# A fused four-layer kernel on eight cores: rotated queries and keys fed to the feature matmuls in three parts, and another order of the work

## The chip, the cores and the metric

One Trainium2 chip, eight cores, all running the same program. Core b computes batch entry b (1024 rows of 128 channels) by itself; nothing is exchanged. The metric is the device time in microseconds of the slowest core, taken over whole runs.

## What is computed

Four residual layers on x, each of the form x + layernorm(f(layernorm(x))). The lines that matter here are those of the first one, an attention with rotated heads and random features:

```python
qkv = x @ w_qkv.T                       # 16 heads of 8 channels
q, k = apply_rope(q, k)                 # re = t1*cos - t2*sin ; im = t1*sin + t2*cos
q_phi = sorf_phi(q, signs, scales, 32)  # exp(W q - |q|^2 / 2) / sqrt(32)
k_phi = sorf_phi(k, signs, scales, 32)  # W: three sign flips and Hadamard transforms
S = einsum('chlm,chld->chmd', k_phi, v); sum_k = sum(k_phi, axis=2)
numer = einsum('chlm,chmd->chld', q_phi, S)
denom = maximum(einsum('chlm,chm->chl', q_phi, sum_k), 1e-6)
return (numer / denom) @ w_out.T
```

The second layer is a gate times a squared relu of mixed neighbouring rows, the third a linear recurrence over the rows (a scan), the fourth a mixture of 8 experts (top 2) with a shared expert: silu(x Wg) * (x Wu), weighed, times Wd.

## The kernel before

Everything is written out by hand: each engine has one list of calls (PE, ACT, DVE, POOL, SP), and semaphores tie them together. The 1024 rows are 8 tiles of 128. Stage A (the attention's projections and features) runs over two halves of four tiles (argument a = 0, 1); the rest of A and stages B, C and R (router) run over four chunks of two tiles (c = 0 to 3); stage X (experts) runs over three blocks of 2, 4 and 2 tiles, with 14 slices of hidden units (k) in each. An engine takes its calls strictly in the order of its list, so a call that waits holds up all behind it.

Stage A per half: four transposes (L511), ScalarE copies the result to xta (L516), PE projects values (L538), keys and queries (L530), and keys and queries a second time with the channels of each pair swapped (L523, `a_swapped_pe`). The position of w is 0 for queries and 1 for keys. DVE multiplies the plain projection by cosines (L551) and the swapped one by sines (L559), and a third operation from SBUF to SBUF adds the two (L565, `a_rope_dve`). ScalarE squares the swapped projection (L544). The feature matmuls (L582 for keys, L642 for queries) then have two parts, the rotated sum and the squares; `feat` holds their weights, 32 rows for each group of four heads, and four groups g stand in four groups of 32 rows. Half of `feat` is loaded (`halves`, 256 KB), the rest is computed by the calls named sorf (L409 to L436). Then exponentials (L590, L649), the state (L603, L607), and per chunk the quotient: `a_heads_pe` (L665), a reciprocal (L673) and a product (L676), then the output projection (L685).

Chunk 0 is driven through A, B, C and R as fast as it goes: r_transpose(0) (L402), a copy to xh (L873), then the first expert matmul (L990). From there PE works through 84 groups of three matmuls (L990, L991, L993: gate or up projection of one slice) and 42 down projections (L1029), with what is left of chunks 1 to 3 between them. `keep_clock_pe` (L280) is a pair of matmuls on zeros, put in places where PE would otherwise idle. GpSimd (POOL) computes inverse roots (L379), the exponentials of the router (L910), the low parts of the split expert weights (`split_lo_pool`, L489, eight pieces of 440 columns) and the weighing of the routed slices (L1016).

The bank of PSUM that each step writes is given by hand in the tables BANK_A and BANK; `take` makes PE wait until the last reader of the bank is through. The slices' own banks are 4, 5 and 6 in rotation. The code of the steps that the change touches:

## Time and profile before

| | before |
|---|---|
| device time, three runs | 159.48 us median (158.94, 160.05) |
| span of the profiled execution (slowest core) | 140.3 us |
| PE busy | 129.5 us (92%) |
| DVE busy | 89.5 us (64%) |
| ACT busy | 64.4 us (46%) |
| POOL busy | 83.6 us (60%) |
| chain that ended last: PE, DVE, ACT, DMA | 68%, 13%, 5%, 5% |
| DMA moved | 6.17 MB, nearly all before 25 us |

The span is the time from the first to the last instruction in the profile. The device time holds about 19 us more, which lies around the span. A row of the timeline gives start, duration, engine, line, operation, output and input, and in brackets how long the engine idled before it and what it waited for. PE's rows overlap: a matmul's duration contains its latency, and what PE takes for it is the distance to the next start.

### The profile page before, as it was taken

How to read it: one execution, taken by the hardware profiler on the slowest of the kernel's cores; microseconds unless marked ns; L12 is line 12 of the kernel's file. 1: busy time of each engine (PE TensorE's matmuls, PEld its weight loads, DVE VectorE, ACT ScalarE, POOL GpSimd, SP SyncE). 2: the span in 40 equal slices, each digit the busy share in tenths (PEclk: the TensorE clock that was granted, in tenths of full speed). 3: DMA queues.
4: the chain of work that ended last, by engine and by line, in shares of the span. 5: the costliest groups of instructions: out<-in, count | busy, mean ns of one | idle time of the engine just before them, and what ended most of it. 6: DMA issues, size and time to landing. Idle time of an engine off the chain costs nothing.

```text
span 140.3 us, 2768 instructions; the slowest of 8 cores (139.5 to 140.3 us)
## 1 busy us (share of the span) xinstructions
PE 129.5 (92%) x960; PEld 95.2 (68%) x960; DVE 89.5 (64%) x310; ACT 64.4 (46%) x193; POOL 83.6 (60%) x123
## 2 busy tenths in 40 slices
PE   6999799999979879899999999999999999999950
PEld 2346299654346738699999887867676677899930
DVE  2466991059979997979977637881938535742331
ACT  4013449960663665486576322335172423454320
POOL 0615600483583598746499697806889775239761
PEclk9999999999999999999999999999999999999999
DMA  6699991000000000000000000000000001000012
GB/s 85 172 253 390 312 311 46 5 0 2 5 0 7 2 0 0 0 0 2 5 0 0 0 0 5 0 0 2 0 0 2 0 5 37 0 0 0 0 37 75
DMA packets 2717, 6.17 MB, mean 44 GB/s; under 512 B 272, under 2 KB 1296, under 8 KB 2704
## 3 DMA queue, kind: packets, MB, share of 16 engines
q1 hardware_dynamic: 2704, 6.01, 14.7%
q8 instruction: 7, 0.11, 0.3%
q14 instruction: 6, 0.05, 0.1%
HBM read 5.49 MB, written 0.52 MB: 43 GB/s over the span
## 4 chain that ended last, share of the span: by engine, by line
PE 68%; DVE 13%; ACT 5%; DMA 5%; issue 3%; POOL 2%; SPq 1%; POOLq 1%; DVEq 0%; ACTq 0%
PE bank L1029 17%; PE bank L990 10%; PE bank L993 9%; PE bank L991 9%; DMA xres<-x 5%; PE bank L582 3%; PE bank L642 3%; DVE den L673 2%; ACT qphi L649 2%; PE bank L665 2%; DVE xres L395 2%; PE bank L1043 1%; PE bank L842 1%; PE bank L603 1%; PE bank L607 1%
## 5 line engine op out<-in xcount | busy, mean ns | idle before, releaser
L1016 POOL TENSOR_TENSOR kphi<-kphi,wu_st 128x256 f32<-128x256 f32 (+1 forms) x33 | 29.6, 921 | 12.5 <-ACT wu_st L956 10.0
L1007 DVE TENSOR_TENSOR kphi<-bank,wg_st 128x256 f32<-128x256 f32 (+3 forms) x42 | 21.2, 510 | 17.4 <-PE bank L993 9.7
L999 ACT ACTIVATE wg_st<-bank 128x256 f32<-128x256 f32 (+3 forms) x42 | 19.0, 455 | 25.5 <-PE bank L993 22.5
L1029 PE MATMUL bank<-kphi,wd_sb 128*128 128x256 f32 (+3 forms) x84 | 29.7, 450 | 0.0
L990 PE MATMUL bank<-xh,wu_lo 128*128 128x256 f32 (+3 forms) x42 | 18.3, 435 | 0.0
L990 PE MATMUL bank<-xh,wg_lo 128*128 128x256 f32 (+3 forms) x42 | 17.7, 422 | 0.0
L1029 PEld LDWEIGHTS bank<-kphi,wd_sb 128*128 128x128 f32 (+1 forms) x84 | 14.4, 189 | 2.1 <-issue 0.5
L910 POOL TENSOR_TENSOR ew<-euler,ew 128x16 f32<-128x16 f32 x4 | 11.6, 2908 | 4.4 <-DVE ew L903 4.4
L993 PE MATMUL bank<-xl,wg_hi 128*128 128x256 f32 (+3 forms) x42 | 13.5, 321 | 0.0
L991 PE MATMUL bank<-xh,wg_hi 128*128 128x256 f32 (+3 forms) x42 | 13.4, 319 | 0.0
L991 PE MATMUL bank<-xh,wu_hi 128*128 128x256 f32 (+3 forms) x42 | 13.4, 319 | 0.0
L993 PE MATMUL bank<-xl,wu_hi 128*128 128x256 f32 (+3 forms) x42 | 13.4, 319 | 0.0
L323 ACT ACTIVATE yb<-bank 128x128 f32<-128x128 f32 x24 | 6.4, 278 | 9.4 <-PE bank L685 4.1
L489 POOL TENSOR_TENSOR wg_lo<-wg_st,wg_hi 128x440 fp32r<-128x440 f32 x4 | 4.4, 1118 | 9.5 <-ACT wg_hi L483 9.5
L991 PEld LDWEIGHTS bank<-xh,wu_hi 128*128 128x128 f32 (+1 forms) x42 | 7.9, 187 | 2.0 <-issue 1.5
L990 PEld LDWEIGHTS bank<-xh,wu_lo 128*128 128x128 f32 (+1 forms) x42 | 7.9, 187 | 1.9 <-issue 1.2
L990 PEld LDWEIGHTS bank<-xh,wg_lo 128*128 128x128 f32 (+1 forms) x42 | 7.9, 187 | 1.8 <-issue 0.7
L991 PEld LDWEIGHTS bank<-xh,wg_hi 128*128 128x128 f32 (+1 forms) x42 | 7.9, 187 | 1.6 <-issue 1.2
L993 PEld LDWEIGHTS bank<-xl,wg_hi 128*128 128x128 f32 (+1 forms) x42 | 7.8, 186 | 0.7
L993 PEld LDWEIGHTS bank<-xl,wu_hi 128*128 128x128 f32 (+1 forms) x42 | 7.8, 186 | 0.7
L673 DVE RECIPROCAL den<-bank 128x256 f32<-128x256 f32 x4 | 7.0, 1748 | 0.1
L280 PE MATMUL bank<-zeros 128*128 128x512 bf16 x22 | 6.3, 402 | 0.2 <-DVE xta L676 0.2
(183 smaller groups left out, 287.1 us busy)
## 6 DMA issues: line engine op xcount, KB each, us to landing
cos_sin<-rope SPq DMA_DIRECT2D x2, 512.0 KB, 8.6
wd_sb<-wd SPq DMA_DIRECT2D x1, 896.0 KB, 15.1
wg_st<-wg SPq DMA_DIRECT2D x1, 880.0 KB, 11.3
wu_st<-wu SPq DMA_DIRECT2D x1, 880.0 KB, 13.7
xres<-x SPq DMA_DIRECT2D x4, 128.0 KB, 4.5
out<-xres SPq DMA_DIRECT2D x4, 128.0 KB, 1.7
wqkv_sb<-wqkv SPq DMA_DIRECT2D x1, 320.0 KB, 6.7
mats_sb<-mats SPq DMA_DIRECT2D x1, 320.0 KB, 9.1
```

Source lines behind the costliest of these rows:

```text
L280: pe.matmul(banks[k][:, :], zeros[:, 0:P], zeros[:, :], start=True, stop=True)
L323: ins = act.activation(yb[:, i, :], y(i), ACT.Square, scale=D ** -0.5, accum_out=ln.mv[:, i, 1:2])
L489: pool.tensor_tensor(lo[:, s], st[:, s], hi[:, s].bitcast(F32), ALU.subtract).then_inc(s_lo[n], 1)
L673: dve.reciprocal(den[:, :], banks[BANK["dn", c]][:, 0:WC]).then_inc(a_den, 1)
L910: pool.tensor_tensor(ew[:, s, :], euler[:, :].rearrange("p (t e) -> p t e", t=TC), ew[:, s, :], ALU.pow).then_inc(r_exp, 1)
L990: pe.matmul(y, lo[:, c], xh[:, x_cols(b)], start=True, stop=False)
L991: pe.matmul(y, hi[:, c], xh[:, x_cols(b)], start=False, stop=False)
L993: pe.matmul(y, hi[:, c], xl[:, x_cols(b)], start=False, stop=True).then_inc(x_u if up else x_g, 1)
L999: act.activation(sil[0:m, n % SIL_RING, 0:x_wide(b)], banks[hidden_bank(b, k, 0)][0:m, 0:x_wide(b)], ACT.Silu).then_inc(x_sil, 1)
L1007: dve.tensor_tensor(gc[0:m, n % GU_RING, 0:x_wide(b)], banks[hidden_bank(b, k, 1)][0:m, 0:x_wide(b)], sil[0:m, n % SIL_RING, 0:x_wide(b)], ...
L1016: pool.tensor_tensor(z, z, cw[:, x_cols(b)], ALU.mult).then_inc(x_gc, 1)
L1029: pe.matmul(banks[Y_BANK][:, 0:x_wide(b)], wd_sb[0:m, j, :], gc[0:m, n % GU_RING, 0:x_wide(b)], start=(k == 0), stop=(k == NJ - 1)).then_i ...
```

## The change

- The swapped projections (L523, four of 512 columns) and the rotated sums (L565, four of 128x512) are gone. The sign-flipped sine table multiplies the plain projection instead, and the swap of the channels of a pair is moved into the weights: `feat` has three parts, COS, SIN and SQ (squares), and each feature matmul runs over all three. `a_keys_pe` and `a_queries_pe` take the part as an argument, and each part waits only for its own input.
- `feat`'s SQ part is computed by one ScalarE operation (`own_halves_act`), so `halves` (256 KB) isn't loaded, and wqkv is 192 KB, not 320 KB. The sorf calls compute two versions (two operations for one at two places); the last is one operation of 128x256, not two of 64x256.
- The pieces of the weight split come in the order 3, 0, 1, 2, and an expert matmul waits only for the pieces that it reads. A first silu and the router's copy to cw wait for all pieces of the one weight whose memory they write over.
- The list of every engine is ordered anew, and the tables of banks are new. The number of `keep_clock_pe` calls is the same (11). `silu_table_act` is gone; both programs have two table loads of ScalarE, at the start and ahead of the first silu.

The core of the diff:

```diff
-W_LIN, W_SWAP, W_V = (0, 2), (1, 3), 4
+W_LIN, W_V = (0, 1), 2
...
-        def a_swapped_pe(pe, a, w):
-            k = BANK_A["swap", a, w]
...
-            act.wait_ge(a_swap[w], a + 1)
-            act.activation(block_a(lsq[:, w, 1, :], a), banks[BANK_A["swap", a, w]][:, :], ACT.Square).then_inc(a_sq[w], 1)
+            act.wait_ge(a_lin[w], a + 1)
+            act.activation(block_a(parts[:, w, SQ, :], a), banks[BANK_A["lin", a, w]][:, :], ACT.Square).then_inc(a_sq[w], 1)
...
-        def a_rope_dve(dve, a, w):
-            dve.wait_ge(a_cos[w], a + 1)
-            dve.wait_ge(a_sin[w], a + 1)
-            dve.tensor_tensor(block_a(lsq[:, w, 0, :], a), rot[:, w, :], swp[:, w, :], ALU.add).then_inc(a_rope[w], 1)
+            dve.tensor_tensor(block_a(parts[:, w, COS, :], a), banks[BANK_A["lin", a, w]][:, :],
+                              block_a(cos_sin[:, 0, :], a), ALU.mult).then_inc(a_cos[w], 1)
...
+            dve.tensor_tensor(block_a(parts[:, w, SIN, :], a), banks[BANK_A["lin", a, w]][:, :],
+                              block_a(cos_sin[:, 1, :], a), ALU.mult).then_inc(a_sin[w], 1)
...
+        def part_ready(pe, a, w, part):
+
+            if part == SQ:
+                after(pe, s_half_own, 1)
+                after(pe, a_sq[w], a + 1)
+            else:
+                after(pe, s_sorf_v, 4)
+                after(pe, (a_cos if part == COS else a_sin)[w], a + 1)
...
             for q, i in enumerate(tiles_a(a)):
-                for part in range(2):
-                    for g in range(NG):
-                        r, k, f = slice(g * GR, (g + 1) * GR), g // 2, g % 2
-                        ins = pe.matmul(tile(banks[BANK["kf", a, g]], q), tile(lsq[r, KEYS, part, :], i),
-                                        feat[r, k if part == 0 else 1 - k, f * P:(f + 1) * P],
-                                        start=(part == 0), stop=(part == 1))
...
+                for g in range(NG):
+                    r = slice(g * GR, (g + 1) * GR)
+                    ins = pe.matmul(tile(banks[BANK["kf", a, g]], q), tile(parts[r, KEYS, part, :], i), feat[r, part, :],
+                                    start=(part == SQ and q == 0), stop=(part == SIN), skip_group_check=True)
...
+        SPLIT_ORDER = (3, 0, 1, 2)
...
-            after(pe, s_lo[up], 4)
+            after(pe, s_lo[up], 1 + max(SPLIT_ORDER.index(q // SPLIT) for q in (j * P, j * P + m - 1)))
...
-            sp.dma_start(feat[:, :, :], halves).then_inc(l_feat, 16)
...
             c_transpose_pe(pe, 1)
-            r_transpose_pe(pe, 0)
-            c_in_pe(pe, 1)
-            c_skip_pe(pe, 1)
             x_hidden_pe(pe, 0, 0, 0)
```

What the new order does is seen in the instructions of each engine. First PE in stage A, from the first half's transposes (L511 before, L522 after) on; L530 or L534 is the plain projection, L523 the swapped one, L582 or L586 the keys' features. Before:

```order
L511 MATMUL bank<-cst,xn 128x128 [waits in_a_done,s_sorf_v]
L511 MATMUL bank<-cst,xn 128x128 [waits in_a_done] x3
L523 MATMUL bank<-xta,wqkv_sb 128x512
L530 MATMUL bank<-xta,wqkv_sb 128x512 [waits a_v,a_xt]
L523 MATMUL bank<-xta,wqkv_sb 128x512
L582 MATMUL bank<-feat,lsq 128x128 [waits a_cosk,a_sqk,a_cosq,a_ropek,s_sorf_v]
L582 MATMUL bank<-feat,lsq 128x128 x31
```

and now:

```order
L522 MATMUL bank<-cst,xn 128x128 [waits in_a_done] x4
L586 MATMUL bank<-feat,parts 128x128 [waits s_sorf_v,a_sqk,s_half_own]
L586 MATMUL bank<-feat,parts 128x128 x15
L534 MATMUL bank<-xta,wqkv_sb 128x512 [waits s_sorf_v,a_xt]
L586 MATMUL bank<-feat,parts 128x128 [waits a_cosk,s_sorf_v]
L586 MATMUL bank<-feat,parts 128x128 x15
L586 MATMUL bank<-feat,parts 128x128 [waits a_sink]
L586 MATMUL bank<-feat,parts 128x128 x15
```

The squares' part now stands ahead of the second half's projection, and 48 feature matmuls take the place of 32.

Second, DVE ahead of the router's input of chunk 0 (xn<-...in_r_r). The rows in between are the recurrence's input of chunk 1 (xn<-...in_c_r), the statistics of B's output of chunk 2 (out_b_st), and chunk 0's residual. Before:

```order
L332 SCALAR_TENSOR_TENSOR xn,cov<-xres,in_c_mv,bank 128x128 x2
L336 TENSOR_SCALAR known<-need 128x2
L338 TENSOR_SCALAR cov<-cov 128x2
L387 TENSOR_SCALAR xn<-xres,in_c_mv,in_c_r 128x128 x2
L763 SCALAR_TENSOR_TENSOR yb<-rgate,bank 128x256
L346 SCALAR_TENSOR_TENSOR cov<-out_c_r,cov 128x2
L350 SCALAR_TENSOR_TENSOR need<-cov,out_c_r,known 128x1 x2
L313 BN_STATS out_b_st<-yb 128x6 x2
L316 BN_AGGR out_b_mv<-out_b_st 128x2 x2
L395 SCALAR_TENSOR_TENSOR xres<-bank,out_c_r,xres 128x128 x2
L387 TENSOR_SCALAR xn<-xres,in_c_mv,in_r_r 128x128 x2
```

and now:

```order
L329 SCALAR_TENSOR_TENSOR xn,cov<-xres,in_c_mv,bank 128x128 x2
L333 TENSOR_SCALAR known<-need 128x2
L335 TENSOR_SCALAR cov<-cov 128x2
L343 SCALAR_TENSOR_TENSOR cov<-out_c_r,cov 128x2
L347 SCALAR_TENSOR_TENSOR need<-cov,out_c_r,known 128x1 x2
L392 SCALAR_TENSOR_TENSOR xres<-bank,out_c_r,xres 128x128 x2
L758 SCALAR_TENSOR_TENSOR yb<-rgate,bank 128x256
L384 TENSOR_SCALAR xn<-xres,in_c_mv,in_r_r 128x128 x2
L310 BN_STATS out_b_st<-yb 128x6 x2
L313 BN_AGGR out_b_mv<-out_b_st 128x2 x2
L384 TENSOR_SCALAR xn<-xres,in_c_mv,in_c_r 128x128 x2
```

The recurrence's input of chunk 1 and B's statistics of chunk 2 have moved from ahead of the router's input to behind it.

Third, PE at the hand-over to the experts. Before, the router's transposes are followed by the recurrence's projection (L809) and skip term (L834) of chunk 1:

```order
L402 MATMUL bank<-cst,xn 128x128 [waits in_c_done] x2
L402 MATMUL bank<-cst,xn 128x128 [waits in_r_done,b_kr]
L402 MATMUL bank<-cst,xn 128x128 [waits in_r_done]
L809 MATMUL bank<-ut,cst 128x256 [waits b_r,c_xt]
L834 MATMUL bank<-skip_sb,ut 128x128 [waits b_r]
L834 MATMUL bank<-skip_sb,ut 128x128
L990 MATMUL bank<-xh,wg_lo 128x256 [waits out_c_done,r_hi,s_glo]
```

and now by chunk 3's gate projection (L718, L719) and chunk 1's transposes for the recurrence:

```order
L399 MATMUL bank<-cst,xn 128x128 [waits in_r_done,b_y]
L399 MATMUL bank<-cst,xn 128x128 [waits in_r_done]
L718 MATMUL bank<-mix_now,xs 128x128
L719 MATMUL bank<-mix_prev,xs 128x128
L718 MATMUL bank<-mix_now,xs 128x128
L719 MATMUL bank<-mix_prev,xs 128x128
L399 MATMUL bank<-cst,xn 128x128 [waits in_c_done,out_c_done]
L399 MATMUL bank<-cst,xn 128x128 [waits in_c_done]
L986 MATMUL bank<-xh,wg_lo 128x256 [waits b_r,r_hi,s_glo]
```

The first expert matmul now stands behind the transposes of chunk 1, while that chunk's projection and skip term stand further down, between expert matmuls.

## Rows read from the trace of the kernel before

**Rows 1.** Spans and granted clock by core.

```profile
core 1: 140.3 us, clock 1.000
...
die 0 (median of its cores): 139.9 us, clock 0.996
```

**Rows 2.** Windows: length, busy PE, PEld, DVE, ACT, POOL, PEclk, DMA share, GB/s.

```profile
5.00:10.00 5.00, 5.00 (x21) 2.21 (x20) 2.53 (x12) 0.60 (x1) 1.24 (x5) 1.00 1.04 264
...
55.00:60.00 5.00, 4.37 (x32) 3.70 (x32) 4.48 (x25) 2.60 (x10) 3.79 (x8) 1.00 0.00 0
...
100.00:110.00 10.00, 10.00 (x40) 6.72 (x39) 6.71 (x10) 4.24 (x16) 7.86 (x10) 1.00 0.00 1
```

**Rows 3.** Chain that ended last, in order of time: start, us, what.

```profile
13.68 0.60 DVE rot L551
...
24.76 1.93 PE bank L642 x16
...
30.26 0.50 ACT qphi L649
30.90 1.19 PE bank L665 x16
```

**Rows 4.** Timeline, PE and DVE, up to the state's mask.

```profile
7.06 0.28 DVE L409 TENSOR_TENSOR sorf_a<-cst 64x128 f32<-64x128 f32 x1 [1.49 <-DMA cst<-consts]
...
8.44 0.66 PE L511 MATMUL bank<-cst,xn 128*128 128x128 f32 x4
...
9.12 0.49 DVE L313 BATCH_NORM_STATS2 in_a_st<-xres 128x6 f32<-128x128 f32 x2 [0.29 <-DMA xres<-x]
...
12.56 1.02 PE L530 MATMUL bank<-xta,wqkv_sb 128*128 128x512 f32 x2
...
13.42 0.60 PE L511 MATMUL bank<-cst,xn 128*128 128x128 f32 x4
...
17.52 2.07 PE L582 MATMUL bank<-feat,lsq 32*128 32x128 f32 x64 [0.83 <-DVE rot L551]
...
28.64 0.42 DVE L614 TENSOR_TENSOR stm<-bank,cst 128x256 f32<-128x256 f32 x1 [7.15 <-PE bank L607]
```

**Rows 5.** Lines L565 and L436: duration ns min/median/max, first and last start.

```profile
L565 DVE TENSOR_TENSOR lsq<-rot,swp x4: 685/693/1102, 15.7 to 34.1; 128x512 f32<-128x512 f32 x4
...
L436 DVE TENSOR_TENSOR feat<-sorf_c,cst x2: 416/580/745, 14.5 to 14.9; 64x256 f32<-64x256 f32 x2
```

**Rows 6.** Timeline, DVE's rows between the first quotient and the router's input.

```profile
34.09 0.69 DVE L565 TENSOR_TENSOR lsq<-rot,swp 128x512 f32<-128x512 f32 x1
...
41.10 1.75 DVE L673 RECIPROCAL den<-bank 128x256 f32<-128x256 f32 x1
...
56.73 0.60 DVE L387 TENSOR_SCALAR xn<-xres,in_c_mv,in_c_r 128x128 f32<-128x128 f32 x2
...
58.14 0.48 DVE L313 BATCH_NORM_STATS2 out_b_st<-yb 128x6 f32<-128x128 f32 x2
...
59.25 0.60 DVE L387 TENSOR_SCALAR xn<-xres,in_c_mv,in_r_r 128x128 f32<-128x128 f32 x2
```

**Rows 7.** Timeline, PE at the hand-over to the experts.

```profile
59.73 0.49 PE L402 MATMUL bank<-cst,xn 128*128 128x128 f32 x2 [0.63 <-DVE xn L387]
...
60.06 0.61 PE L809 MATMUL bank<-ut,cst 128*128 128x256 f32 x2
...
60.51 0.61 PE L834 MATMUL bank<-skip_sb,ut 128*128 128x128 f32 x4
...
60.87 0.36 PE L990 MATMUL bank<-xh,wg_lo 128*128 128x256 f32 x1
```

**Rows 8.** Timeline, the router's exponential and DVE's last step; page, a split piece.

```profile
64.30 2.92 POOL L910 TENSOR_TENSOR ew<-euler,ew 128x16 f32<-128x16 f32 x1 [1.17 <-DVE ew L903]
...
69.23 0.48 DVE L942 TENSOR_SCALAR cexp<-mk,low 128x128 f32<-128x128 f32 x2
...
L489 POOL TENSOR_TENSOR wg_lo<-wg_st,wg_hi 128x440 fp32r<-128x440 f32 x4 | 4.4, 1118 | 9.5 <-ACT wg_hi L483 9.5
```

More of the change, by code:

```diff
@@ L104, in rows, with build @@
     return P if j < NJ - 1 else LAST
-def build(nc, x, consts, wqkv, halves, rope, mats, wg, wu, wd, out):
+def build(nc, x, consts, wqkv, rope, mats, wg, wu, wd, out):
     ctx = ExitStack()
@@ L153, in build @@
         xta = sb("xta", [P, L])
[L154 to L157 removed]
+        parts = sb("parts", [P, 2, 3, L])
         vals = sb("vals", [P, NT, D])
@@ L521, in a_linear_pe @@
             after(pe, a_xt, a + 1)
[L522 removed]
+            take(pe, k, a_sin[w], a + 1)
             pe.matmul(banks[k][:, :], wqkv_sb[:, W_LIN[w], :], block_a(xta, a), start=True, stop=True).then_inc(a_lin[w], 1)
[L525 to L530 removed]
         def a_values_pe(pe, a):
@@ L630, in a_state_dve, with a_queries_pe @@
             dve.tensor_copy(sbd[:, :, :], z[:, 0:2 * P].rearrange("p (k v) -> p k v", k=2)).then_inc(a_state, 1)
[L632 to L645 removed]
+        def a_queries_pe(pe, a, part):
+            part_ready(pe, a, QUERIES, part)
+            if part == SQ:
+                for g in range(NG):
+                    take(pe, BANK["qf", a, g], a_qe, NG * a + g + 1)
+            for g in range(NG):
+                r = slice(g * GR, (g + 1) * GR)
+                ins = pe.matmul(banks[BANK["qf", a, g]][:, :], feat[r, part, :], block_a(parts[r, QUERIES, part, :], a),
+                                start=(part == SQ), stop=(part == SIN), skip_group_check=True)
+                if part == SIN:
+                    ins.then_inc(a_qf, 1)
         def a_queries_act(act, a, g):
```

539 lines of the change are left out of this document (259 added, 280 removed), and 30 rows, old and new, of the table BANK.

## The prediction, made before the changed kernel ran

> **What bounds the kernel now.** The cores first: the slowest has 140.3 us at full clock and a die's median core 139.9, so one core speaks for all [rows 1]. Then the windows, which show two regimes. From 60 us on PE is busy all the time; before that it isn't, though the pairs of matmuls on zeros fill part of it, and from 55 to 60 us DVE is busy for 4.48 of 5 us [rows 2]. PE's timeline gives the border: it waits 0.63 us for the router's input, runs the router's transposes at 59.73, and starts the first expert matmul at 60.87 [rows 7]. What PE has left at that moment fills the time up to the last down projection without a gap. So the end comes earlier by exactly as much as the first expert matmul does, less the work that is moved behind it. The first 60 us are a chain across all engines, and the chain of waits names its pieces: rotation on DVE (13.68), the queries' feature matmuls (1.93 us), the last exponential of the queries, behind which the first quotient matmuls start at 30.90 [rows 3].
>
> **The front up to the state.** The transposes of the first half started at 8.44, though the constants had landed by 7.06 [rows 4]: DVE stood waiting for the constants in a call ahead of the second chunk's normalisation. The two have changed places, so the transposes start near 7.1 and all behind them 1.3 us earlier. The second half's tiles wait for x, which landed at 9.12 [rows 4]. 128 KB less are queued ahead of them, which at the 264 GB/s of that window [rows 2] is 0.5 us. PE ran the second transposes at 13.42 behind a projection of 0.86 us (12.56 to 13.42) [rows 4], and now has nothing ahead of them; I put their end at 12.9, right behind the normalisation on DVE (near 12.6), a microsecond earlier than before.
>
> DVE: a 128x512 operation takes 0.60 us from start to start [rows 3]. Two sums of keys and two of queries, at 0.69 us typically, 1.10 at worst, are gone [rows 5]; the features' scale is one operation where two took 416 and 745 ns [rows 5]. A 128x256 operation of two SBUF inputs isn't among the rows apart from GpSimd's work; I take the lower of the two, 0.42, as its length in elements for each row is the same, with 0.75 as the upper bound and 0.3 as the lower, and 0.5 for the doubled operation ahead of it (an estimate). From about 12.6 this gives 13.55, then six multiplications: 13.55 + 6 x 0.60 = 17.15 for both halves of keys and the first half of queries.
>
> So PE takes over as the bound of this stage. 64 instructions of the keys' features took 2.07 us for two parts [rows 4], so the third costs 1.0 for each half; for the queries it is half of 1.93, or 0.97 [rows 3]. In all this adds 2.0 + 0.97 and removes three projections of 0.86 ahead of the state, +0.4. The idle 0.83 us ahead of the keys' features [rows 4] is gone, since the squares' part runs while DVE still rotates. The first half of keys, from 12.9 on: squares' part 1.0, second half's projection 0.86, cosine 1.0, sine 1.0, and 0.25 of waits for DVE, 17.0. From there I go by what stood between 17.52 and the state's end before: the mask on DVE at 28.64 follows it by about 0.15 [rows 4], so 28.5, and 11.0 us for both halves of keys, values, queries and state. Less the first half's 2.0, plus 1.0 and 0.97 for the third parts, it is 10.95, and the state ends at **27.95**, only 0.55 us earlier. The range of this term is 0 (the parts don't overlap as I think) to 1.2.
>
> **The quotient.** It started at 30.90, 0.64 us behind the start of the last exponential [rows 3]. That exponential had ScalarE's squares of the second half ahead of it, and is now ahead of them, done near 28.3 by my count. What comes last is now the state's mask (0.42), two transposes and the copy behind it, 1.8 us in all by an estimate with a mask and a copy of 0.42 each and a projection of 0.86: 29.75. So -1.15 here. DVE then had a rotated sum of 0.69 us between the first two quotients (34.09) [rows 6], and has none: the second quotient comes more than 1.5 us earlier. Against this PE now runs two parts of the second queries ahead of the first output projection; two of 0.97 behind two groups of quotients end at 33.6, some 0.4 us behind the first quotient, which costs this of that step and nothing of the second quotient. The third reciprocal, which started at 41.10 [rows 6], I put at 39.6 (-1.5): -1.15, -0.69 for the sum, and +0.34 for what PE now does first.
>
> **From there to the router.** DVE has little air from 41 us to the router's input at 59.25 [rows 6], and its list ahead of that input is the same but for two items, which now stand behind it: the recurrence's input of chunk 1 (56.73, 0.60 us) and B's statistics of chunk 2 (58.14, 0.48, with 0.14 for the second step) [rows 6]. That makes -1.5 - 1.2, or 56.55. But the first expert matmul now stands behind chunk 1's transposes, and these want just what was moved: 56.55 + 3 x 0.62 for router's input, statistics and recurrence's input give 58.4, and about as long from DVE's end to the end of two transposes as before (59.85 to 60.06, and a wait for a semaphore), 0.35, give **58.75**. The first expert matmul goes from 60.87 [rows 7] to there: **-2.12**.
>
> **What is moved behind it.** Chunk 1's projection (60.06 to 60.51, 0.45) and skip term (60.51 to 60.87, 0.36) stood ahead and now stand behind [rows 7]: **+0.81**. Nothing is moved the other way: the gate projection of chunk 3 stood ahead in both. The experts' own matmuls are the same in number and form. The weight split's new order and the finer waits cost nothing: the pieces were ready before, and PE didn't wait for them.
>
> The sum is -1.31 us: a span of 139.0 us for the 140.3 [rows 1]. The profiled execution's device time isn't listed apart; I take what lies around the span as unchanged and set the sum against the 159.48 us median of the runs: **158.2 us**.
>
> **A rule against the trace.** The same sum operation took 693 ns as median and 1102 ns at most, and the feature scales 416 and 745 [rows 5]; the long ones lie where GpSimd was working. The Trainium skill (SBUF — State Buffer, "SBUF: two separate sides") says that a VectorE operation with two SBUF inputs and a GpSimd operation that reads SBUF exclude each other for a whole instruction. By that rule the 0.41 and 0.33 us of excess were blocking; the sum above has them gone already, since both operations fall where GpSimd has nothing to do. A piece of the weight split has moved behind the router's exponential of chunk 0, beside the small steps of the top-2 choice, which is the second rival.
>
> **The rivals.** (1) *The front gives little* (0.22). If ScalarE or PE in stage A end where they ended, the state term is 0 and the exponentials move less: the quotient is earlier by 0.6, and the first expert matmul by 2.12 - 0.55 = 1.6 at most; with half of the DVE term lost to latencies it is 1.3, and with the +0.81 -0.5, or 159.0 us. For it: the stage adds PE work. Against it: PE idled there. (2) *The router's steps are pushed* (0.13). The split piece (1118 ns on GpSimd [rows 8]) runs just behind the exponential of 2.92 us, when DVE does the choice that ended with the 69.23 row [rows 8]. If it blocks DVE once, the routed weights come 1.1 us later; they had about 0.6 in hand, so PE stalls 0.5: 158.7 us. (3) *More than I counted* (0.22). If DVE's idle time, 0.52 us in the window from 55 to 60 [rows 2], goes too, and the state ends by the upper bound of its term (0.65 us more), the sum is -2.3 to -2.5: 157.1 us. (4) *Slower* (0.13). The logits of chunks 1 and 2 now use banks of the slices' rotation, and an expert matmul behind each waits until DVE has read them. For chunk 2 that reading stands behind chunk 1's choice, which waits for an exponential of 2.92 us and takes 2.3 us [rows 8]. By my count it is done 1.9 us before PE needs it. If GpSimd reaches that exponential more than 1.9 us late, behind its weighing, PE stands still; from 3.2 us late the gain is gone, and with a delay as long as another exponential, 2.92 us on top, it is slower by 1.3 to 1.6: 161.0 us.
>
> **How the numbers follow.** The forecast has 0.30 for itself (157.7 to 158.7), at -0.8%, within 1%, which is about what a measurement of this kernel can tell from no change. Rival 3 and the forecast's near edge lie beyond -1% (157.9): 0.22 + 0.30 x 0.4 = 0.34. The rest of the forecast with rivals 1 and 2 is within 1%: 0.18 + 0.22 + 0.13 = 0.53. Slower by over 1% is 0.13. The range leaves out about a tenth at each end: from 156.9 (rival 3 with another 0.2) to 160.3 (rival 4 with half its stall). The forecast's own range stands above.
>
> **What would show it.** Right: no sum operation on DVE, cosine and sine products back to back and done near 17.2 us; the state's end near 27.95; the first quotient matmul near 29.75 and the third reciprocal near 39.6; first expert matmul near 58.75; PE without waits from there, and 74.4 us from it to the last down projection. Wrong: PE waiting in the expert stage for DVE's reading of logits (rival 4) or for the routed weights (rival 2); the first quotient at 30.3 or later (rival 1); a long DVE operation beside a GpSimd one in the first 60 us.

## The result, and the profile after

The changed kernel took 159.65 us (median of 22 executions, 142.78 to 160.17), the kernel before 159.31 us beside it (median of 22, 158.70 to 160.42). In most executions, of either kernel, one to four pairs of neighbouring cores run at a granted clock near 0.82, and an execution that has such a pair takes some 16 us longer. Two executions of the changed kernel had none, at 142.78 and 143.78 us; by its times, each of the 22 of the kernel before had one. The ratio of 0.898 (95% interval 0.894 to 0.903) that comes with the result compares those two with executions of the other kind, so it says nothing of the change. Like with like, the change made neither faster: 159.68 against 159.31 with such cores; without them 142.81 (6 executions, 141.88 to 143.86, of all runs of the changed kernel as it is) against 142.48 (11, 142.08 to 143.13).

Spans and clocks by core, changed kernel:

```profile
core 0: 139.2 us, clock 0.991
core 1: 139.3 us, clock 0.994
core 2: 140.6 us, clock 0.986
core 3: 139.4 us, clock 0.991
core 4: 157.3 us, clock 0.828
core 5: 157.5 us, clock 0.823
core 6: 156.8 us, clock 0.827
core 7: 157.2 us, clock 0.821
```

In the profile of the kernel before, which [rows 1] is from, all eight cores were at 0.989 to 1.000 and 139.5 to 140.3 us; here four are at 0.82 and 157 us. This execution took 159.27 us, 1.8 more than its slowest span. That is so in every execution of every kernel below: 1.7 to 1.9 us lie around the span, not 19.

The page of the slowest core, and its windows (columns as in [rows 2]):

```profile
span 157.5 us, 2910 instructions; the slowest of 8 cores (139.2 to 157.5 us)
PE 148.1 (94%) x1034; PEld 112.4 (71%) x1034; DVE 87.2 (55%) x307; ACT 64.8 (41%) x193; POOL 83.2 (53%) x123
PEclk9998888888888888888888888888888888888886
PE 89%; ACT 3%; DMA 3%; DVE 1%; POOL 1%; issue 1%; POOLq 0%; SPq 0%; DVEq 0%; ACTq 0%
```

```profile
12.00:20.00 8.00, 8.00 (x128) 6.30 (x130) 5.99 (x14) 3.28 (x6) 0.33 (x1) 0.85 0.98 318
20.00:30.00 10.00, 10.00 (x220) 8.66 (x216) 0.00 (x0) 8.50 (x18) 5.48 (x6) 0.81 0.06 23
30.00:40.00 10.00, 10.00 (x100) 4.49 (x92) 7.17 (x14) 1.47 (x6) 3.06 (x5) 0.81 0.00 1
40.00:50.00 10.00, 9.08 (x66) 5.59 (x64) 7.75 (x21) 6.02 (x22) 5.02 (x12) 0.81 0.01 2
50.00:60.00 10.00, 9.41 (x50) 7.54 (x51) 8.87 (x43) 5.41 (x24) 5.86 (x13) 0.81 0.00 1
```

The clock is at 1.00 up to 13 us, 0.90 in the next microsecond and 0.81 from 14 to 150 us, near the end of PE's work. PE then has next to no idle time: 1.5 of the 48 us from 12 to 60. The chain is 89% PE where it was 68%.

On a core at full clock (core 1, the one of the rows before) the changed front can be set against the forecast. PE:

```profile
6.51 0.79 PE L522 MATMUL bank<-cst,xn 128*128 128x128 f32 x4 [0.48 <-DMA cst<-consts]
11.42 1.00 PE L522 MATMUL bank<-cst,xn 128*128 128x128 f32 x4
12.35 1.17 PE L586 MATMUL bank<-feat,parts 32*128 32x128 f32 x32
...
17.59 2.28 PE L586 MATMUL bank<-feat,parts 32*128 32x128 f32 x69
21.55 1.04 PE L586 MATMUL bank<-feat,parts 32*128 32x128 f32 x26 [1.68 <-issue]
...
28.84 1.12 PE L534 MATMUL bank<-xta,wqkv_sb 128*128 128x512 f32 x2
30.70 0.64 PE L660 MATMUL bank<-qphi,sbd 128*32 128x256 f32 x8
58.94 0.36 PE L986 MATMUL bank<-xh,wg_lo 128*128 128x256 f32 x1
130.21 3.19 PE L1026 MATMUL bank<-kphi,wd_sb 128*128 128x256 f32 x14
```

and DVE:

```profile
12.38 0.43 DVE L437 TENSOR_TENSOR feat<-sorf_c,cst 128x256 f32<-128x256 f32 x1
15.85 0.68 DVE L561 TENSOR_TENSOR parts<-bank,cos_sin 128x512 f32<-128x512 f32 x1
28.98 0.42 DVE L617 TENSOR_TENSOR stm<-bank,cst 128x256 f32<-128x256 f32 x1 [11.46 <-PE bank L610]
40.53 1.75 DVE L668 RECIPROCAL den<-bank 128x256 f32<-128x256 f32 x1
57.06 0.60 DVE L384 TENSOR_SCALAR xn<-xres,in_c_mv,in_r_r 128x128 f32<-128x128 f32 x2
```

One row is in no step of mine: in the middle of the second half's key features PE stands for 1.68 us on "issue", waiting for nothing of the program. On core 1 the change takes the first expert matmul from 60.87 to 58.94 and the span from 140.3 to 139.3, although this stand is in its way. Core 1 was the slowest of the kernel before, so this pair flatters the change. As medians of all profiled cores at full clock (26 of the kernel before, 18 of the changed one) the first quotient goes from 30.58 to 30.84, the first expert matmul from 60.44 to 59.08 and the span from 139.9 to 139.35 us.

### The profile page after: what moved, and what is told of

Its sections match the earlier page's. It is cut to its first block, busy times and chain, and to the rows that moved or that the text cites. A ratio compares the mean times of both kernels' runs of the same rounds, so it can differ in the third digit from the quotient of the medians.

```text
span 157.5 us, 2910 instructions; the slowest of 8 cores (139.2 to 157.5 us)
## 1 busy us (share of the span) xinstructions
PE 148.1 (94%) x1034; PEld 112.4 (71%) x1034; DVE 87.2 (55%) x307; ACT 64.8 (41%) x193; POOL 83.2 (53%) x123
## 4 chain that ended last, share of the span: by engine, by line
PE 89%; ACT 3%; DMA 3%; DVE 1%; POOL 1%; issue 1%; POOLq 0%; SPq 0%; DVEq 0%; ACTq 0%
PE bank L1026 19%; PE bank L986 10%; PE bank L987 9%; PE bank L989 9%; PE bank L586 5%; PE bank L643 4%; PE bank L660 3%; DMA xres<-x 3%; PE bank L534 3%; PE bank L277 2%; PE bank L399 2%; PE bank L728 2%; PE bank L1040 2%; PE bank L542 2%; PE bank L804 2%; PE bank L751 1%
## 5 line engine op out<-in xcount | busy, mean ns | idle before, releaser
L1026 PE MATMUL bank<-kphi,wd_sb 128*128 128x256 f32 (+3 forms) x84 | 35.1, 524 | 0.0
L986 PE MATMUL bank<-xh,wu_lo 128*128 128x256 f32 (+3 forms) x42 | 19.6, 467 | 0.0
L986 PE MATMUL bank<-xh,wg_lo 128*128 128x256 f32 (+3 forms) x42 | 19.4, 461 | 0.0
L1026 PEld LDWEIGHTS bank<-kphi,wd_sb 128*128 128x128 f32 (+1 forms) x84 | 16.6, 221 | 2.7 <-issue 1.2
L500 POOL TENSOR_TENSOR wu_lo<-wu_st,wu_hi 128x440 fp32r<-128x440 f32 x4 | 4.5, 1124 | 12.1 <-ACT wu_hi L493 12.1
L987 PEld LDWEIGHTS bank<-xh,wu_hi 128*128 128x128 f32 (+1 forms) x42 | 9.2, 220 | 2.3 <-issue 1.8
L989 PEld LDWEIGHTS bank<-xl,wg_hi 128*128 128x128 f32 (+1 forms) x42 | 9.2, 219 | 0.7
L989 PEld LDWEIGHTS bank<-xl,wu_hi 128*128 128x128 f32 (+1 forms) x42 | 9.2, 218 | 0.7
L586 PEld LDWEIGHTS bank<-feat,parts 32*128 32x128 f32 x192 | 7.0, 216 | 1.4 <-issue 1.3
L586 PE MATMUL bank<-feat,parts 32*128 32x128 f32 x192 | 7.8, 311 | 0.0
## 6 DMA issues: line engine op xcount, KB each, us to landing
wu_st<-wu SPq DMA_DIRECT2D x1, 880.0 KB, 12.9
```

The source lines that it names most:

```text
L586: ins = pe.matmul(tile(banks[BANK["kf", a, g]], q), tile(parts[r, KEYS, part, :], i), feat[r, part, :], start=(part == SQ and q == 0), sto ...
L986: pe.matmul(y, lo[:, c], xh[:, x_cols(b)], start=True, stop=False)
L987: pe.matmul(y, hi[:, c], xh[:, x_cols(b)], start=False, stop=False)
L989: pe.matmul(y, hi[:, c], xl[:, x_cols(b)], start=False, stop=True).then_inc(x_u if up else x_g, 1)
L1026: pe.matmul(banks[Y_BANK][:, 0:x_wide(b)], wd_sb[0:m, j, :], gc[0:m, n % GU_RING, 0:x_wide(b)], start=(k == 0), stop=(k == NJ - 1)).then_i ...
```

## The experiments

The kernels ran on five chips, A to E, each beside the kernel before on the same chip. "Full" and "0.82" are medians of the spans of cores at those clocks, with their number. One core's span is a finer measure than the execution's time, which is that of the worst of eight.

| chip | kernel | full (cores) | 0.82 (cores) | executions: time, median |
|---|---|---|---|---|
| not recorded | changed, first 22 | 139.75 (90) | 157.3 (86) | 22: 159.65 |
| A | before | 140.1 (50) | 156.35 (38) | 11: 158.63 |
| A | a_again | 139.3 (32) | 156.75 (32) | 8: 159.01 |
| A | no_pairs | 139.55 (32) | 155.3 (8) | 5: 157.17 |
| A | pe28 | 145.35 (26) | 164.2 (22) | 6: 166.25 |
| B | before | 139.9 (118) | 156.5 (18) | 17: 143.13 |
| B | late_wd | 137.55 (48) | none | 6: 139.93 |
| B | pad4 | 139.2 (78) | 156.9 (2) | 10: 141.80 |
| B | no_square | 135.85 (32) | none | 4: 138.14 |
| C | before | 139.9 (32) | 156.6 (104) | 17: 158.94 |
| C | b_late_wd | 139.15 (28) | 156.6 (68) | 12: 159.01 |
| C | late_fill | 137.8 (38) | 156.9 (10) | 6: 150.19 |
| C | const_late | 139.6 (24) | 157.05 (24) | 6: 159.37 |
| D | before | 139.9 (28) | 156.5 (60) | 11: 158.90 |
| D | late_trim | 138.0 (48) | none | 6: 141.05 |
| D | fill | 139.1 (48) | none | 6: 142.83 |
| D | no_square2 | 135.8 (26) | 153.15 (6) | 4: 147.01 |
| E | before | 140.1 (34) | 156.5 (54) | 11: 158.84 |
| E | a_again2 | 139.25 (42) | 156.6 (6) | 6: 143.35 |
| E | fill2 | 139.4 (44) | 157.0 (4) | 6: 143.52 |
| E | late_trim2 | 138.3 (44) | 156.5 (4) | 6: 141.21 |

(The kernel before ran as b_again on A, b_again2 on B and b_again3 on C, too, for its profile.) The changed kernel's cores at 0.82 ended at 156.6 to 157.3 us from one chip to another, so a difference of a few tenths is read on one chip alone. A median over executions jumps with the number of those that have a core at 0.82, so late_fill's 150.19 or no_square2's 147.01 say little by themselves.

**What sets the time.** The changed kernel once more, unchanged:

> The changed kernel as it is. Theory T (the time is set by cores whose granted clock is 0.81 to 0.83; only about 2 us lie around the slowest core's span, not 19): median 159.2 to 160.2, each execution's time 1.5 to 2.5 us above its slowest core's span, and that core near 157 us at a clock of 0.82 to 0.83 in almost every execution; against the kernel before 0 to +0.5%. Rival U (some 19 us lie around a span of 139 us, and the front's gain of 1 us or more reaches the time): every core near 139 us in most executions, and a median of 157.9 to 158.6.

Measured: 159.01 us in the median of 8; slowest core 156.3 to 157.6 us at 0.82, in all 8; 1.75 to 1.83 us around the span. Against the kernel before on this chip +0.2%. U has fallen.

Extra work for PE in the expert stage:

```diff
             y = banks[z][0:m, 0:x_wide(b)]
+            if b == 1:
+                pe.matmul(banks[z][:, :], zeros[:, 0:P], zeros[:, :], start=True, stop=True)
```

> The changed kernel with 28 matmuls on zeros of 512 columns more, one ahead of each gate and up projection of the experts' second block. T: PE is the bound there on every core; 28 x 0.26 = 7.3 us at the clock of 0.81 and 28 x 0.213 = 6.0 us on a core at full clock, so about 167 us. Rival U: 6.0 us whichever core sets the time, 165.6 us. If PE had slack there, less than 2 us.

Measured: +7.45 us on cores at 0.82 (164.2 against 156.75), +6.05 at full clock (145.35 against 139.3), time 166.25 for about 167 expected. The work was priced at 7.3 and 6.0 us: in the expert stage PE is the bound on every core, and the cores at 0.82 set the time.

**The front at the lower clock.** For this a profile of the kernel before with cores at 0.82 was wanted. In b_again and b_again2 all eight cores of the profiled execution were at full clock (139.3 to 140.7 us), which leaves their expectations open; in b_again3 six cores were at 0.82.

> The kernel before as it is, for a profile whose slowest core has the lower clock. T: that core's span is 156.5 to 157.3 us, PE has next to no waits on it from 12 us on, and its first expert matmul starts at 64 to 65 us where the changed kernel's starts at 64.5. If the front's gain of 1.9 us at the first expert matmul also held at the lower clock, it would start at 66.4 or later.

> The kernel before once more, for a profile of a core at the lower clock. T: slowest core's span 156 to 157.3 us, its first expert matmul at 64.0 to 64.8 us (156.35 less the changed kernel's 93.0 us from there to the end, plus the 1.0 us of two matmul groups that the change moved behind it), against 64.5 in the changed kernel. If the change's gain of 1.9 us at that matmul held at the lower clock too: 66.4.

> The kernel before, for a profile of a core at the lower clock. T (at the granted clock of 0.81 the front is bound by PE's work and not by the chain that the change shortens): span 156 to 157.3 us, first expert matmul at 64.0 to 64.8 us against 64.5 in the changed kernel. If the change's gain of 1.9 us at that matmul held at the lower clock too: 66.4.

Timeline of PE in b_again3, core 0 (span 156.7 us, clock 0.826):

```profile
32.61 1.26 PE L665 MATMUL bank<-qphi,sbd 128*32 128x256 f32 x16
65.03 0.40 PE L990 MATMUL bank<-xh,wg_lo 128*128 128x256 f32 x1
```

and in the changed kernel, core 5:

```profile
33.06 2.31 PE L660 MATMUL bank<-qphi,sbd 128*32 128x256 f32 x32
64.49 0.40 PE L986 MATMUL bank<-xh,wg_lo 128*128 128x256 f32 x1
```

These two cores are one pair of many, and a core's x lands up to a microsecond sooner or later. Over six cores of each kernel at this clock (changed: 4 to 7 of its profile, 0 and 1 of a_again) the first quotient stood at 32.55 before and 32.67 now, the first expert matmul at 64.98 (64.59 to 65.35) and 64.10 (63.33 to 64.49), as medians. So the gain at that matmul, 1.4 us at full clock as a median, is 0.9 here, and at either clock all of it comes behind the first quotient. From it to the end it was 91.7 us before and 92.9 now (156.7 less 65.03, 156.3 less 63.41): the two groups moved behind it, 0.81 us at full clock and 1.0 here, and 0.2 more. -0.9 + 1.2 is +0.3, and the spans on chip A differ by +0.40 (156.75 against 156.35; on chip E by +0.1, with only six cores of the changed kernel): a small loss where the clock is 0.81. The six cores before are of one execution, so the 0.9 is known to a few tenths only. T gave 64.0 to 64.8 for the kernel before; its side is right (66.4 was the other), its size 0.2 off. The windows of b_again3, core 0, suggest why so little is to be had:

```profile
12.00:20.00 8.00, 7.77 (x84) 4.83 (x83) 7.43 (x17) 2.56 (x5) 3.46 (x5) 0.85 1.03 335
20.00:30.00 10.00, 9.98 (x212) 7.40 (x210) 0.67 (x2) 8.63 (x19) 2.19 (x2) 0.81 0.18 68
30.00:40.00 10.00, 10.00 (x70) 4.30 (x67) 8.38 (x15) 2.73 (x9) 5.30 (x6) 0.81 0.01 2
40.00:50.00 10.00, 8.52 (x64) 5.08 (x62) 8.03 (x22) 4.73 (x17) 4.68 (x10) 0.81 0.01 2
50.00:60.00 10.00, 9.51 (x51) 7.63 (x52) 8.66 (x40) 6.21 (x28) 7.86 (x15) 0.81 0.00 1
```

From 12 to 60 us PE stands for 2.2 us in all, against 1.5 in the changed kernel. A shorter chain on VectorE frees at most these 2.2 us (by the profile's busy times, and besides what the matmuls on zeros cover), while PE's third part of the features is paid in full.

The squares' part left out of the features (this changes what is computed: the term of the squared length is missing in the exponentials), by taking `a_keys_pe(pe, a, SQ)` and `a_queries_pe(pe, a, SQ)` out of PE's order and starting the sums with the cosine part:

> The changed kernel without the squares' part of the key and query features (the term of the squared length is left out of the exponentials), with 128 short matmuls of keys and 8 of 512 columns of queries fewer. Theory T (from 12 us on PE's work at the granted clock of 0.81 sets the slow cores' time): PE's work falls by 3.9 us at full clock or 4.9 at 0.81; slow cores 3.5 to 4.9 us shorter, 151.8 to 153.3, and the median with them, near 154.5. On cores at full clock, where the front is a chain of waits, 1.5 to 3.9 us shorter. Rival R (the front of the slow cores is set by the same chain over VectorE and ScalarE as at full clock): less than 1.5 us on the slow cores.

> The changed kernel without the squares' part of the features, once more, since no core ran at the lower clock the first time. T: cores at a granted clock of 0.82 end 3.5 to 4.9 us earlier (PE's work is 3.9 us less at full clock, 4.9 at 0.81), 152 to 153.4. Rival R (the front there is set by the chain over the other engines): 155.4 or more. At full clock 135.85, as the first time, 3.4 to 3.6 less than the changed kernel.

Measured: 135.85 and 135.8 at full clock; 153.15 on six cores at 0.82 (152.0 to 153.9), 3.4 to 3.6 us less than the changed kernel's 156.6 to 156.75 on E and A (the kernel before was at 156.35 to 156.6 on every chip). That is T's side and not R's: up to the state, PE's work sets most of the time of these cores. It doesn't tell the two clocks apart, though, since cores at full clock lost as much (139.25 less 135.8 is 3.4 us), part of it by the stand near 20 us, which fell to 0.17 us on every core without the squares' part.

The eleven pairs of matmuls on zeros left out, by removing the calls of `keep_clock_pe`:

> The changed kernel without the eleven pairs of matmuls on zeros behind the warm-up (the warm-up stays). Each matmul of a pair takes 0.26 us of PE at the granted clock of 0.81. T, with PE as the bound of the slow cores from 12 us on: 22 x 0.26 = 5.8 us of PE work gone, of which 2 to 3 us are given back where PE now waits; 156 to 158 us. Rival W (what holds the cores at 0.81 is not in the pairs, but without them the granted clock falls to half in the front): first 60 us longer by 5 us or more, 164 us or above. Rival U: the same as the changed kernel within 1 us.

Measured: 155.3 on eight cores at 0.82, 1.45 us less than the changed kernel where I had put 2.8 to 3.8 us of net gain; 157.17 us, or 157.49 over the three executions that had such cores. Eight of the eleven pairs lie from 36 to 60 us, where PE waits for the chain even at 0.81; that they cover that wait fits the small gain, and was not tested apart. W has fallen, as these cores ended at 154.7 to 156.5 us; at full clock the spans stayed at 139.55, though 16 of 32 cores had a mean clock of 0.966 to 0.984.

**The stand near 20 us.** The load of `wd` held back:

```diff
             sp.dma_start(wu_st[:, :], wu).then_inc(l_up, 16)
+            sp.wait_ge(a_state, 1)
             sp.dma_start(wd_sb[:, :, :], wd).then_inc(l_down, 16)
```

> The changed kernel, but the load of the down projections' weights (896 KB) is started only when the state is masked, near 30 us; it is wanted near 64 us. The changed kernel shows PE standing still for 1.0 to 2.0 us near 20 us, waiting for nothing of the program, on most cores at full clock, and on none at the lower one. Theory F (PE's next instructions are fetched late because the weight loads fill the DMA engines until 21 us): that gap falls below 0.5 us, the cores at full clock end about 1.0 us earlier (138.3 for 139.3), those at the lower clock within 0.3 us of the changed kernel's 156.75. Theory G (the short matmuls of the keys' features run faster than their instructions can be fetched, whatever else is transferred): the gap stays at 1.0 to 2.0 us and no core's span moves by more than 0.3 us.

Measured: no core of the profile has a stand; cores at full clock end at 137.55 us (48 of them) for 139.3 on chips A and E, more than F said; the time is 139.93 us against 142.5 of the kernel before in executions without a core at 0.82, a ratio of 0.982 (95% interval 0.979 to 0.985), so whether it reaches 2% is open. No core at 0.82 came, so that half of the expectation is open.

Windows of PE and the DMA engines, changed kernel, core 1:

```profile
18.00:20.00 2.00, 1.87 (x65) 1.68 (x59) 0.00 (x0) 2.00 (x5) 0.00 (x0) 1.00 1.00 315
20.00:22.00 2.00, 0.45 (x15) 0.46 (x19) 0.00 (x0) 0.18 (x1) 0.00 (x0) 1.00 0.52 215
```

the same in late_wd, core 1:

```profile
18.00:20.00 2.00, 2.00 (x52) 1.88 (x54) 0.60 (x3) 1.98 (x5) 0.00 (x0) 1.00 0.06 22
20.00:22.00 2.00, 2.00 (x72) 1.78 (x68) 0.00 (x0) 1.62 (x4) 0.00 (x0) 1.00 0.04 8
```

and the queues of the changed kernel from 18 to 20 us, core 1 (packets, MB, share of 16 engines):

```profile
q1 hardware_dynamic: 98, 0.61, 97.6%
q8 instruction: 1, 0.02, 2.8%
```

Ahead of the stand the DMA engines are full (share 1.00), and one packet of instructions goes through among 98 of weights; with the load held back the engines are nearly free and PE runs on. That most of the stand belongs to the weights' transfer is shown: 14 of 18 cores of the changed kernel at full clock had 1.0 to 2.0 us of it, and with the load held back 3 of 32 cores (late_wd, late_fill, late_trim, late_trim2) had 0.4 to 0.7 and the rest none. That PE was out of instructions is the reading that fits it: nothing in the program released it, and the traffic has an instruction queue of its own. No run shows it directly. The stand goes with the clock, too: at 0.82 no core of the changed kernel has more than 0.4 us of it.

The same edit in the kernel before, and four matmuls on zeros ahead of the second half's key features in the changed one:

> The kernel before with the same edit: the load of the down projections' weights starts only when the state is masked. With it the changed kernel's cores at full clock ended at 137.55 us for 139.3. Theory F (the change's front gave what was worked out, and a late fetch of PE's instructions took it back): the kernel before, whose gap near 20 us is 0.2 to 1.3 us with a median near 0.4, gains 0.3 to 0.7 us, so 139.2 to 139.6 at full clock, and the change itself is then worth 1.7 to 2.1 us. Rival G (whatever the later load gives, it gives both): 1.75 us here too, 138.2, and the change stays worth 0.6. At the lower clock: within 0.3 us of 156.4.

> The changed kernel with four matmuls on zeros of 512 columns more, ahead of the second half's key features. If the gap near 20 us is a wait for instructions to arrive, the 4 x 0.213 = 0.85 us lie inside it on a core at full clock, and its span grows by less than 0.3 us; at the lower clock, where PE has no gap, the span grows by 4 x 0.26 = 1.05 us, and so does the median. If the gap goes with the number of instructions executed and not with time, both grow by 0.85 to 1.05 us.

b_late_wd: 139.15 at full clock for 139.9, so 0.75 us, just above F's 0.7. With the later load in both, the change is worth 1.6 us of span at full clock (139.15 to 137.55, on two chips where the kernel before had 139.9 each), and without it 0.6 to 0.85. That the kernel before loses less to the stand because its second half of keys is 64 short matmuls, not 96, is argued only: the 26 profiled cores of the kernel before at full clock had from 0 to 1.8 us of it, with a median of 0.36. At 0.82 156.6 both: nothing. The ratio of times is 0.999 (95% interval 0.995 to 1.003), since every execution had cores at 0.82. pad4: at full clock 139.2, nothing for 0.85 us of work, as a stand that ends at a fixed time would have it; in its profile the stands had shrunk to 1.3 us at most, and three of eight cores had none. At 0.82 156.9 on only two cores, where T wanted 157.8. That contradicts T at this place, on thin evidence. pad4's time against the kernel before, executions without a core at 0.82, is a ratio of 0.995 (95% interval 0.992 to 0.998). It had one core in 78 with the clock at one half (below), where the changed kernel had 23 in 164, so it is the change at its luckiest.

**The first step.**

```diff
-            a_in_dve(dve, 1)
             sorf_signs_dve(dve)
+            a_in_dve(dve, 1)
```

> The changed kernel with one line of VectorE's order put back: the signs of the rotation, which wait for the constants, stand ahead of the normalisation of the second chunk again. My step 1 had the first transposes 1.3 us earlier and all behind them too. If the start of that chain sets the front, a core at full clock ends 0.6 to 1.3 us later (139.9 to 140.6). If the second half's tiles, which wait for x, set it, the transposes of the first half are later by 0.5 us or more and the end moves by less than 0.3 us.

Measured: 139.6 at full clock and 157.05 at 0.82, beside 139.25 to 139.75 and 156.6 to 157.3 for the changed kernel on other chips. So the order of these two calls is worth 0.3 us at most, and doesn't even set the first transposes: they start at 6.5 to 7.4 us with it put back and at 6.5 to 7.9 in the changed kernel, and on most cores wait for the constants to land. The 8.44 of the kernel before had another cause on core 1, which PE's rows show:

```profile
6.27 1.88 PE L280 MATMUL bank<-zeros 128*128 128x512 bf16 x6
8.08 0.43 PE L415 MATMUL bank<-sorf_a,cst 64*64 64x128 f32 x2
```

PE had three pairs on zeros and a sorf step ahead of these transposes and went from one to the next without a wait. The changed kernel has one pair there.

**The clock at one half.** In the changed kernel 23 of 164 cores at full clock (three sets of executions) had a mean below 0.985 and a span of 141.6 us in the median; none of 292 in the kernel before. In an execution without cores at 0.82 such a core sets the time, which is why the changed kernel was no faster in these (142.81 against 142.48) though its typical core was. Windows of late_wd, core 7 (141.9 us, clock 0.975), and PE's timeline ahead of the fall:

```profile
7.00:9.00 2.00, 0.52 (x3) 0.31 (x3) 1.34 (x8) 0.00 (x0) 1.27 (x3) 0.89 1.06 269
9.00:14.00 5.00, 5.00 (x16) 3.18 (x17) 3.41 (x18) 1.39 (x3) 2.49 (x6) 0.50 1.01 359
```

```profile
5.72 0.59 PE L277 MATMUL bank<-zeros 128*128 128x512 bf16 x2
7.81 0.50 PE L522 MATMUL bank<-cst,xn 128*128 128x128 f32 x2 [1.49 <-DVE xn L384]
8.98 0.73 PE L522 MATMUL bank<-cst,xn 128*128 128x128 f32 x2 [0.67 <-DVE xn L384]
```

The level is 1.2 GHz (0.50) from 9 to 14 us, behind 2.2 us in which PE stood for tiles that came late. The kernel before had three pairs on zeros there (6 matmuls from 6.27 on), the changed one has one. Put back, with and without the later load:

```diff
             keep_clock_pe(pe, 3)
+            keep_clock_pe(pe, 3)
+            keep_clock_pe(pe, 3)
             a_transpose_pe(pe, 0)
```

> The changed kernel with the later load and with two more pairs of matmuls on zeros between the warm-up and the first transposes, where the kernel before had them. In the changed kernel 16 of 90 cores at full clock had a mean of 0.966 to 0.982 instead, and ended at up to 142.1 us; in one such core the granted clock was at 0.50 from about 9 to 14 us, behind 2.2 us in which PE stood. In the kernel before none of over 150 had that. Theory H (the two pairs that the change took from this place had covered that stand): no core below 0.985, slowest core of an execution 138.2, time 140.0 in every undisturbed execution. Rival: 1 core in 20 or more still below 0.985. Both: the median of a core stays at 137.55 at full clock, within 0.3 us of 156.75 at the lower one, since PE waits there anyway.

> The changed kernel with the two pairs of matmuls on zeros put back ahead of the first transposes, and nothing else. Theory H (the fall of the granted clock to half, near 9 us, comes from the stand of PE that these pairs had covered): 0 to 1 in 20 of the cores at full clock with a mean below 0.985, for 16 in 90 of the changed kernel; the median of the others unchanged at 139.2 to 139.5. Rival: 1 in 8 or more, as before. At the lower clock unchanged (PE waits there anyway), 156.7 to 157.3.

> The changed kernel with the two pairs of matmuls on zeros put back ahead of the first transposes, once more. The first time 0 of its 48 cores ran at 0.82, where the kernel before beside it had 60 of 88. Theory K: at most 1 core in 8, and executions of 141.6 to 144.0 us in the main. Theory C: 3 cores in 10 or more, and a median near 159.

Measured over the three: 9 of 130 cores below 0.985 (7%), against 23 of 164 (14%) of the changed kernel and 26 of 316 (8%) when late_wd, pad4 and pe28, whose first 12 us are the same, are counted with it. H has fallen: the two pairs alone don't hold the clock. What made the kernel before safe from it (none of 292) stays open. late_fill had one such core (139.7 us, 0.978), whose clock fell at 14 us, behind another wait for x.

**Which cores go to 0.82.** In fill not one of 48 cores did, with 60 of 88 in the kernel before beside it, so three kernels ran side by side once more:

> The changed kernel as it is, beside the next two on one chip. In 30 executions so far 118 of its 240 cores ran at a granted clock of 0.82, and all but two executions had some. Theory C (whether a core falls to that clock is drawn by the chip alone): about as large a share of cores as in the kernel before beside it, and as in the next two kernels. Theory K (it goes with what PE does in the first 10 us): about half of the cores again, median 159.0 to 159.7, while the next kernel has next to none.

> The changed kernel with the later load and three pairs of matmuls on zeros ahead of the first transposes and one behind them, but none of the nine pairs further on (18 matmuls). Theory T: at the granted clock of 0.81, where PE never waits long, these cost up to 18 x 0.26 = 4.7 us; taking all 22 gave 1.3 to 1.5 us less on such cores (155.3 for 156.75), so 155.3 to 155.6 here, and a median in executions with such cores of 157.4. At full clock 137.5 to 138.0 as with the pairs. If the nine pairs keep the clock up at full clock and that is worth something, 138.5 or more there.

> The later load, the two pairs put back, and the nine later pairs taken out, once more. The first time 0 of 48 cores at 0.82. Theory K: at most 1 core in 8, median 140.4 to 142.0. Theory C: 3 in 10 or more; then such cores end at 155.3 to 155.6 by the pairs' price, and the median is near 157.4.

late_trim is late_fill without the nine pairs of zeros behind the first transposes' (`keep_clock_pe` with 0, 2, 4 to 10). On chip E 6 of 48 cores of the changed kernel were at 0.82, 4 of 48 of fill2, 4 of 48 of late_trim2, and 54 of 88 of the kernel before. So the pairs aren't the cause (K's form of it has fallen), and a draw of the chip alone isn't either, as the kernel before stands apart on four of the chips. On chip A it doesn't (38 of 88 against 32 of 64). Open. late_trim took 141.05 and 141.21 us in the median, but its one execution with cores at 0.82 had them at 155.7 to 157.7, not at 155.3 to 155.6: what the nine pairs cost there stays open as well, between nothing and 1.5 us. At full clock the cores ended at 138.0 and 138.3 us without the nine pairs, where late_wd had 137.55 and late_fill 137.8 on other chips, and 54 of 92 had a mean clock below 0.985: the nine pairs keep the clock up there, and that is worth about half a microsecond. Of the kernels that compute the same, late_wd has the least time, 139.93 us; at 0.82 the only one clearly below the kernel before is no_pairs, by 1.05 us.

## Why the prediction was wrong

**The step that failed** is the first of the sum's frame: "I take what lies around the span as unchanged and set the sum against the 159.48 us median of the runs". The 19 us between 140.3 and 159.48 were no constant. 1.8 us lie around the span; the rest is that the profiled execution had no core at 0.82 and the timed ones had. I read [rows 1], wrote that one core speaks for all, and had in hand two numbers that could not both be true of one kind of execution. A gap of 12% between the span and the time, for which no row has a cause, should have been a rival with most of the chance: that another core than the profiled ones sets the time. With it the whole sum belongs to another clock. There the first term, -2.12 us at the first expert matmul, measured -0.9, and the second, +0.81 for what is moved behind it, measured +1.2: +0.3 where the sum had -1.31. That would have made 159.8 us of 159.48; 159.65 was measured beside 159.31, and the forecast's 158.2 was 1.4 us too low for that. At full clock the sum missed too, by less: -0.6 to -0.85 of span for -1.31.

The Trainium skill (TensorE: Matmul & The Clock Gate, under "Seeing it yourself") states a peak-current limit that takes a die's TensorE to 13/16 of its clock, 0.81, once three of its cores run dense matmuls, and holds it there. The measured level agrees: 0.81 from 14 to 150 us. That the whole die goes down doesn't: in one execution of a_again cores 0 and 1 were at 0.82 with spans of 156.3, and cores 2 and 3 of the same die at 1.00 with 139.3 and 139.6; it goes by pairs here.

**The steps at full clock**, each against core 1 of the changed kernel, and of late_wd, which has no stand:

| step | before | forecast | changed | late_wd |
|---|---|---|---|---|
| first transposes | 8.44 | 7.1 | 6.51 | 7.47 |
| second transposes' end | 14.02 | 12.9 | 12.42 | 13.57 |
| six products done | | 17.15 | 16.53 | 17.68 |
| state's mask | 28.64 | 28.1 | 28.98 | 27.98 |
| first quotient | 30.90 | 29.75 | 30.70 | 29.70 |
| third reciprocal | 41.10 | 39.6 | 40.53 | 39.53 |
| router's input | 59.25 | 56.55 | 57.06 | 56.07 |
| first expert matmul | 60.87 | 58.75 | 58.94 | 57.94 |
| span | 140.3 | 139.0 | 139.3 | 138.4 |

- *Front up to the state*: the parts overlap as worked out, and the features' scale took 0.43 us for the 0.42 taken. On the changed kernel the state is 0.34 us later instead of 0.55 earlier: the missed term is the stand of 1.68 us, among short matmuls beside a full transfer. Without it, in late_wd, the state, the quotient and the third reciprocal come within 0.15 us of the forecast on core 1. So close a fit is luck of the core: over late_wd's eight the first quotient stood at 28.73 to 33.34, with a median of 29.24. The 1.3 us given to the call's new place were on no path (const_late), and the reading behind them was wrong, as PE had work of its own ahead of these transposes.
- *The quotient*: what comes last is indeed the state's mask, transposes and copy; 1.72 us from mask to quotient, for 1.8. The step itself, forecast at -1.15 us, came out at -0.20 on core 1 and +0.26 as a median, since the state came late.
- *To the router*: forecast 16.95 us from the third reciprocal, measured 16.53; DVE's idle time shrank too. From the router's input to the first expert matmul 1.88 for 2.2.
- *Moved behind, and the expert stage*: from 58.94 to 133.40, the end of the last group, it is 74.46 us for 74.4, with no wait of PE in it.
- *Rivals*: 2 (split piece) and 4 (banks of the logits) didn't happen; PE's only wait behind 60 us is 0.47 ahead of the last output's transposes, as before. Rival 1's sign, a first quotient at 30.3 or later, did appear (30.70), and its 159.0 us is nearer than the forecast's 158.2; but its reasons, that ScalarE or PE end where they ended or that latencies eat half of the DVE term, name neither the stand nor the clock. Rival 3's size (-2.3) is by chance what the change and the later load give together at full clock (139.9 to 137.55).
- *The rule on the two sides of SBUF*: the products and the scale ran at 0.60 and 0.43 us, with no long one among them. It decided nothing.

## What to carry to other kernels

Before a sum is set against a median, the profiled span and the time must be of the same kind of execution: a difference that isn't a few microseconds of launch is a question about other cores, and the granted clock of each core in each run answers it. Where many cores run at 0.81, look at how much PE waits there: this change took from VectorE and gave to PE, and was a small loss on those cores (+0.4 us) though it was a gain at full clock (0.6 to 0.85 us). And a load that is wanted only 40 us later is worth holding back from a stretch of many short matmuls: it gave 1.75 us at full clock here, and 0.75 in the kernel before.

## What the hardware showed that I had not expected

- The pairs: cores go down by pairs of neighbours (0 and 1, 2 and 3, and so on), never one alone, in 772 pairs of 193 executions. On seven such cores, of four profiles, the clock was at 1.00 up to 12 us and at 0.81 from 14 us on. Two executions had cores with means between, 0.845 to 0.882, and 151.7 to 155.4 us; when their clock changed isn't recorded. 12.5% of the cores on chip B (18 of 144 of the kernel before) and 76% on chip C (122 of 160) had it.
- A stand of PE with no releaser, of 1.0 to 2.0 us on most cores at full clock and 0.4 at most at 0.82, that a held-back load of 896 KB removes on all eight cores of late_wd, and that four more matmuls in front of it don't lengthen.
- One core at half clock for about 5 us ends 2.3 us later (141.6 for 139.3), and when no core is at 0.82 it sets the time: the changed kernel's executions then go from 141.88 us, with no such core, to 143.86, with two.
